# New issue orders for all five engines in a one-core transformer layer kernel

**Profiler page.** The page is one execution under the profiler, slowest core; times in us unless marked ns, Lnnn a source line. Parts: engine busy times, 40 slices in busy tenths (PEclk is TensorE's granted clock), DMA queues, the critical chain, the costliest instruction groups (busy, mean ns, idle before and its releaser), DMA issues.

```text
span 485.1 us, 10402 instructions
## 1 busy us (share of the span) xinstructions
PE 446.5 (92%) x3221; PEld 304.9 (63%) x3221; DVE 391.7 (81%) x1333; ACT 324.3 (67%) x621; POOL 350.6 (72%) x440
## 2 busy tenths in 40 slices
...
GB/s 294 144 262 237 239 131 133 152 233 88 265 143 248 149 178 134 218 261 136 213 137 239 159 200 108 261 206 87 237 132 240 156 178 180 167 139 69 46 111 47
DMA packets 51697, 84.39 MB, mean 174 GB/s; under 512 B 9400, under 2 KB 14136, under 8 KB 51640
## 3 DMA queue, kind: packets, MB, share of 16 engines
...
## 4 chain that ended last, share of the span: by engine, by line
PE 60%; DMA 12%; POOL 10%; DVE 7%; ACT 4%; SPq 3%; issue 3%; POOLq 0%; ACTq 0%; DVEq 0%
PE ps_w L572 33%; PE ps_w L582 14%; PE ps_w L669 10%; DMA xn<-x 4%; DMA q_st<-minus_max 3%; ACT probs L803 3%; DVE ps_w L898 2%; POOL xn L399 2%; POOL probs L998 2%; PE ps_w L593 2%; POOL rot L446 1%; POOL rope_t L443 1%; DVE stats L869 1%; POOL high_low L458 1%; DMA k_st<-parts_k 1%
## 5 line engine op out<-in xcount | busy, mean ns | idle before, releaser
L898 DVE CUSTOM_DVE_ANT_0 ps_w<-ps_w,cst 128x384 f32<-128x384 f32 (+3 forms) x512 | 235.3, 521 | 37.3 <-PE ps_w L582 36.8
L803 ACT ACTIVATE probs<-ps_w 128x512 f32<-128x512 f32 x320 | 172.9, 623 | 24.9 <-PE ps_w L582 17.1
L998 POOL TENSOR_SCALAR_AFFINE_SELECT probs<-probs 128x256 f32<-128x256 f32 (+1 forms) x224 | 93.3, 441 | 67.3 <-ACT probs L803 66.9
L572 PE MATMUL ps_w<-xt_hi,wgu_hi 128*128 128x512 f32 x192 | 80.9, 421 | 0.1
L669 PE MATMUL ps_w<-probs,vals 128*32 128x512 f32 (+3 forms) x1024 | 79.9, 438 | 0.9 <-POOL probs L998 0.8
L572 PE MATMUL ps_w<-xt_lo,wgu_hi 128*128 128x512 f32 x192 | 76.5, 398 | 0.0
L582 PE MATMUL ps_w<-k_st,q_st 48*128 48x384 f32 (+3 forms) x512 | 67.9, 349 | 7.6 <-DMA k_st<-parts_k 4.8
L898 DVE DVE_READ_ACCUMULATOR2_ANT row_max<- 128x1 f32 x512 | 72.1, 141 | 0.0
L582 PE MATMUL ps_w<-q_st,k_st 49*128 49x384 f32 (+3 forms) x512 | 66.4, 343 | 4.1 <-DMA q_st<-minus_max 3.7
L582 PEld LDWEIGHTS ps_w<-k_st,q_st 48*128 48x128 f32 x512 | 42.9, 190 | 32.1 <-issue 16.2
L582 PEld LDWEIGHTS ps_w<-q_st,k_st 49*128 49x128 f32 x512 | 40.9, 185 | 34.1 <-issue 16.5
...
## 6 DMA issues: line engine op xcount, KB each, us to landing
...
```

Of the source, the lines that this page charges most:

```text
L572: last = pe.matmul(dst, w, m, start=(i == 0), stop=(i == len(terms) - 1))
L803: nc.scalar.activation(probs[:, 2 * c + a, :], w_of(kind, b, i // 2, a)[:, :], ACT.Exp, scale=QSCALE).then_inc(exp_done, 1)
L898: last = nc.vector.tensor_tensor_reduce(out=ps[:, col:col + w], in0=ps[:, col:col + w], in1=cst[:, C_MASK + SEQ - w:C_MASK + SEQ], scale=1 ...
L998: nc.gpsimd.affine_select(out=v, in_=v, compare_op=ALU.is_ge, fill=0.0, base=0, pattern=[[0, n], [1, P]], channel_multiplier=-1).then_inc( ...
```

**Timings so far.**

| | us |
|---|---|
| median of 3 runs | 486.48 |
| lowest, highest | 485.88, 488.83 |
| the profiled execution's own time | 486.94 |
| its span in the trace | 485.1 |
| TensorE matmul busy | 446.5 (92%) |
| VectorE busy | 391.7 (81%) |
| GpSimd busy | 350.6 (72%) |
| ScalarE busy | 324.3 (67%) |
| mean granted TensorE clock | 0.972 |

**Reference program.**

```
xn = layernorm(x)                                  # x: (8, 512, 256)
q, k, v = xn @ wq + bq, xn @ wk + bk, xn @ wv + bv  # 16 heads of 16 channels
q, k = rope(q), rope(k)
attn = softmax(q @ k.T / sqrt(16) + causal)         # 512 x 512 a head
s = (attn @ v) @ wo + bo
h = silu(xn @ (w_gate/127).T) * (xn @ (w_up/127).T) # 768 hidden
g = silu(h @ (w_down/127).T)
return x + s * g
```

**Patch.** Only the five lists are replaced. Each engine has the same steps as before (234 on SyncE, 678 on TensorE, 617 on ScalarE, 561 on VectorE, 364 on GpSimd), in another order, and TensorE's steps take other banks. The new lists were chosen by their mean over three positions of the raster in which the TensorE clock is granted. The diff is cut here to the ends of each list; the parts between differ in the same manner, by places of a few steps.

```diff
@@ -69,143 +69,144 @@

 ORDER = {
     "sp": """
-        XL0.0 ID0.0 WL0.0 BI0.0 WL1.0 CL0.0 FL0.0 FL1.0 FL2.0 CL1.0 XL0.1 WS0.0 WS1.0 WS2.0 XL0.2 WS3.0 RL0.0 RD0.0 RD1.0 RD2.0
-        WS0.1 RD3.0 MD0.0 WS1.1 WS2.1 MD1.0 WS3.1 RD0.1 SR0.0 OW0.0 XL0.3 MD2.0 RD1.1 SR1.0 OW1.0 WS0.2 MD3.0 VR0.0 RW0.0 RD2.1
...
-        RW1.6 BR1.6 SR0.7 OW0.7 MD2.7 ST0.6 MD3.7 RL0.7 SR1.7 OW1.7 RW0.7 VR0.7 BR0.7 ST0.7
+        XL0.0 WL0.0 WL1.0 BI0.0 ID0.0 FL0.0 CL0.0 CL1.0 FL1.0 FL2.0 XL0.1 WS0.0 WS1.0 WS2.0 XL0.2 WS3.0 RL0.0 RD0.0 RD1.0 RD2.0
+        MD0.0 WS0.1 WS1.1 RD3.0 MD1.0 WS2.1 OW0.0 WS3.1 XL0.3 RD0.1 SR0.0 MD2.0 RD1.1 SR1.0 MD3.0 OW1.0 WS0.2 RW0.0 VR0.0 BR0.0
...
+        VR1.6 BR1.6 OW0.7 SR0.7 MD2.7 MD3.7 ST0.6 SR1.7 OW1.7 RW0.7 VR0.7 BR0.7 RL0.7 ST0.7
     """,
     "pe": """
-        XT0.0@0 XT1.0@1 QK0.0@2 QK1.0@3 QK2.0@4 V0.0@5 QK3.0@6 BO0.0@7 V1.0@0 MX0.0@1 XT0.1@2 XT1.1@3 QK0.1@5 QK1.1@4 QK2.1@0
-        FLAG0.0 G0.0@6 U0.0@2 G1.0@1 G2.0@3 A0.0@75 A1.0@46 A2.0@12 A3.0@37 A4.0@54 A5.0@61 A6.0@23 U1.0@0 MT0.0@7 QK3.1@5 U2.0@4
...
-        A19.7@51 B10.7@37 OP1.6@0 DN1.7@4 MT3.7@3 B11.7@67 B12.7@51 PV5.7 PV6.7 B13.7@03 PV7.7 B14.7@64 B15.7@75 B16.7@10 PV8.7@2
-        PV9.7 B17.7@36 PV10.7 B18.7@47 B19.7@51 PV11.7 PV12.7@0 PV13.7 PV14.7 PV15.7 ON2.7@3 ON3.7@6 AT1.7@4 OP0.7@7 OP1.7@5
+        XT0.0@0 XT1.0@1 QK0.0@2 QK1.0@3 QK2.0@4 QK3.0@5 BO0.0@6 V0.0@7 V1.0@0 XT0.1@1 XT1.1@2 QK0.1@3 MX0.0@7 QK1.1@1 FLAG0.0 G0.0@4
+        G1.0@5 U0.0@2 G2.0@6 QK2.1@3 A0.0@71 A1.0@04 A2.0@52 A3.0@67 A4.0@10 A5.0@45 A6.0@26 U1.0@7 MT0.0@1 QK3.1@0 U2.0@3 A7.0@14
...
+        B10.7@47 DN1.7@0 MT3.7@5 B11.7@41 B12.7@72 PV5.7 PV6.7 PV7.7 B13.7@64 B14.7@50 PV8.7@1 B15.7@72 B16.7@36 PV9.7 B17.7@45
+        PV10.7 B18.7@07 PV11.7 B19.7@23 PV12.7@6 PV13.7 PV14.7 PV15.7 ON2.7@4 ON3.7@5 AT1.7@0 OP0.7@7 OP1.7@2
     """,
     "act": """
-        WQ0.0 WQ1.0 WV0.0 WO0.0 XT0.0 XT1.0 WH0.0 WC0.0 WH1.0 WH2.0 SQ0.0 WC1.0 WC2.0 SQ1.0 HI0.0 V0.0 SQ2.0 HI1.0 HI2.0 V1.0 XT0.1
-        XT1.1 HI3.0 QK0.1 QK1.1 G0.0 HI0.1 G1.0 HL0.0 G2.0 HI1.1 QK2.1 MT0.0 HL1.0 QK3.1 HL2.0 G3.0 B0.0 B1.0 HI2.1 G4.0 B2.0 B3.0
...
-        AT1.6 DN0.7 B14.7 MT2.7 B15.7 B16.7 B17.7 B18.7 B19.7 B20.7 B21.7 DN1.7 MT3.7 B22.7 B23.7 B24.7 B25.7 B26.7 PV1.7 B27.7
-        B28.7 B29.7 B30.7 B31.7 B32.7 B33.7 B34.7 B35.7 B36.7 B37.7 B38.7 B39.7 PV2.7 PV3.7 AT0.7 AT1.7
+        WQ0.0 WV0.0 WQ1.0 XT0.0 XT1.0 WH0.0 WC0.0 WO0.0 SQ0.0 WH1.0 SQ1.0 WC1.0 WH2.0 WC2.0 HI0.0 HI1.0 HI2.0 SQ2.0 XT0.1 XT1.1 V0.0
+        HI3.0 QK0.1 QK1.1 G0.0 V1.0 G1.0 HL0.0 G2.0 HI0.1 HI1.1 QK2.1 MT0.0 HL1.0 QK3.1 B0.0 B1.0 G3.0 HL2.0 G4.0 HI2.1 B2.0 B3.0
...
+        B12.7 B13.7 DN0.7 MT2.7 B14.7 B15.7 B16.7 B17.7 B18.7 B19.7 B20.7 B21.7 DN1.7 B22.7 MT3.7 B23.7 B24.7 B25.7 PV1.7 B26.7
+        B27.7 B28.7 B29.7 B30.7 B31.7 B32.7 B33.7 B34.7 B35.7 B36.7 B37.7 B38.7 B39.7 PV2.7 PV3.7 AT0.7 AT1.7
     """,
     "dve": """
-        MS0.0 ST0.0 NM0.0 WQ0.0 NM1.0 NM2.0 NM3.0 WV0.0 XT0.0 XT1.0 WQ1.0 RP0.0 ST0.1 RP1.0 RP2.0 RP3.0 RP4.0 RP5.0 RP6.0 LO0.0
-        RP7.0 RP8.0 SQ0.0 RP9.0 LO1.0 RP10.0 MX0.0 LO2.0 XT0.1 XT1.1 RP11.0 BO0.0 LO3.0 ST0.2 G0.0 U0.0 G1.0 HL0.0 G2.0 A0.0 A1.0
...
-        A26.7 A27.7 A28.7 A29.7 A30.7 A31.7 A32.7 DN0.7 A33.7 OP0.6 A34.7 A35.7 A36.7 A37.7 A38.7 A39.7 OP1.6 DN1.7 RC0.7 ON2.7
+        ST0.0 WQ0.0 NM0.0 NM1.0 NM2.0 NM3.0 MS0.0 WV0.0 WQ1.0 XT0.0 XT1.0 RP0.0 ST0.1 RP1.0 RP2.0 RP3.0 RP4.0 RP5.0 RP6.0 RP7.0
+        RP8.0 LO0.0 LO1.0 LO2.0 XT0.1 RP9.0 RP10.0 XT1.1 RP11.0 LO3.0 SQ0.0 BO0.0 MX0.0 ST0.2 G0.0 U0.0 G1.0 HL0.0 G2.0 A0.0 A1.0
...
+        A26.7 A27.7 A28.7 A29.7 A30.7 A31.7 DN0.7 A32.7 A33.7 A34.7 A35.7 A36.7 OP0.6 A37.7 A38.7 A39.7 OP1.6 DN1.7 RC0.7 ON2.7
     """,
     "pool": """
-        MS0.0 ONE0.0 RS0.0 WO0.0 WL0.0 WL1.0 WL2.0 RS0.1 NM0.1 NM1.1 NM2.1 NM3.1 WL3.0 WL4.0 WL5.0 WL6.0 WL7.0 WL8.0 RP0.1 RP1.1 RP2.1 RP3.1 LO0.1 RS0.2 NM0.2 RP4.1
...
-        B5.7 NA1.6 B6.7 AT1.6 B7.7 AD0.6 B8.7 B9.7 B10.7 AD1.6 B11.7 B12.7 B13.7 B14.7 B15.7 B16.7 B17.7 B18.7 B19.7 NA0.7 AT0.7
+        ONE0.0 MS0.0 RS0.0 WO0.0 WL0.0 WL1.0 WL2.0 RS0.1 NM0.1 NM1.1 NM2.1 NM3.1 WL3.0 WL4.0 WL5.0 RP0.1 WL6.0 RS0.2 WL7.0 NM0.2
...
+        B15.7 B16.7 B17.7 B18.7 B19.7 NA0.7 AT0.7
     """,
 }
```

More of the change, by code:

```diff
@@ L76 @@
[L76 to L79, removed]
@@ L91 @@
[L91 to L94, removed]
@@ L95 @@
[L95 to L126, removed]
@@ new lines @@
+        G1.0@5 U0.0@2 G2.0@6 QK2.1@3 A0.0@71 A1.0@04 A2.0@52 A3.0@67 A4.0@10 A5.0@45 A6.0@26 U1.0@7 MT0.0@1 QK3.1@0 U2.0@3 A7.0@14
+        B0.0@57 G3.0@2 G4.0@0 A8.0@65 B1.0@17 B2.0@42 U3.0@3 A9.0@01 B3.0@76 G5.0@4 U4.0@2 A10.0@50 V0.1@1 U5.0@7 MT1.0@3 B4.0@45
+        A11.0@16 A12.0@03 PV0.0@4 PV1.0 PV2.0 PV3.0 A13.0@15 A14.0@60 B5.0@27 XT0.2@4 XT1.2@3 DN0.0@2 B6.0@15 A15.0@74 B7.0@63
+        QK0.2@0 MT2.0@1 A16.0@75 B8.0@64 B9.0@32 PV4.0@0 A17.0@76 A18.0@45 A19.0@31 QK1.2@2 G0.1@7 DN1.0@6 A0.1@24 B10.0@57 A1.1@31
@@ new lines @@
+        PV5.0 B11.0@25 PV6.0 PV7.0 A2.1@74 B12.0@32 B13.0@65 MT3.0@0 QK2.2@1 G1.1@3 A3.1@07 A4.1@24 B14.0@65 PV8.0@1 B15.0@06
+        B16.0@57 PV9.0 PV10.0 PV11.0 A5.1@03 B17.0@65 B18.0@27 V1.1@4 A6.1@16 B19.0@05 A7.1@32 U0.1@7 U1.1@1 MT0.1@0 G2.1@4 QK3.2@6
+        U2.1@5 A8.1@03 B0.1@27 B1.1@46 PV12.0@1 PV13.0 PV14.0 PV15.0 B2.1@03 A9.1@27 B3.1@54 G3.1@1 G4.1@6 U3.1@2 A10.1@07 B4.1@35
+        MT1.1@1 G5.1@4 U4.1@6 V0.2@3 U5.1@2 A11.1@10 A12.1@57 B5.1@43 PV0.1@6 PV1.1 PV2.1 PV3.1 B6.1@10 A13.1@43 A14.1@52 XT0.3@6
@@ new lines @@
+        XT1.3@1 DN0.1@7 A15.1@43 A16.1@60 B7.1@15 QK0.3@2 QK1.3@4 A17.1@13 B8.1@56 B9.1@20 G0.2@7 OP0.0@4 A18.1@56 A19.1@21 A0.2@03
+        OP1.0@4 MT2.1@5 DN1.1@6 PV4.1@5 B10.1@21 B11.1@70 A1.2@43 PV5.1 PV6.1 PV7.1 B12.1@21 A2.2@47 B13.1@60 G1.2@5 MT3.1@3 QK2.3@2
+        A3.2@14 A4.2@67 B14.1@35 PV8.1@2 B15.1@01 B16.1@34 PV9.1 PV10.1 PV11.1 B17.1@50 A5.2@61 B18.1@73 MT0.2@4 V1.2@2 B19.1@56
+        A6.2@04 A7.2@17 U0.2@3 G2.2@5 U1.2@0 QK3.3@6 A8.2@24 B0.2@17 PV12.1@5 PV13.1 PV14.1 PV15.1 B1.2@62 A9.2@41 B2.2@37 B3.2@05
@@ new lines @@
+        U2.2@6 G3.2@4 G4.2@2 A10.2@13 B4.2@70 G5.2@4 U3.2@5 MT1.2@7 U4.2@6 V0.3@0 U5.2@1 A11.2@37 A12.2@24 B5.2@50 PV0.2@6 PV1.2
+        PV2.2 PV3.2 A13.2@37 A14.2@52 B6.2@01 XT0.4@6 XT1.4@4 DN0.2@0 A15.2@37 B7.2@16 A16.2@54 QK0.4@2 QK1.4@3 OP0.1@1 MT2.2@6
+        B8.2@70 A17.2@52 A18.2@43 B9.2@61 PV4.2@7 A19.2@05 A0.3@62 DN1.2@1 OP1.1@4 B10.2@30 B11.2@56 A1.3@21 PV5.2 PV6.2 PV7.2
+        A2.3@32 B12.2@05 B13.2@46 MT3.2@1 G0.3@7 QK2.4@0 G1.3@3 A3.3@54 A4.3@61 B14.2@70 PV8.2@2 B15.2@37 B16.2@05 PV9.2 PV10.2
@@ new lines @@
+        PV11.2 B17.2@43 B18.2@76 A5.3@01 MT0.3@5 U0.3@2 V1.3@4 B19.2@03 A6.3@76 A7.3@14 G2.3@0 U1.3@7 QK3.4@3 U2.3@5 A8.3@61 B0.3@24
+        B1.3@37 PV12.2@0 PV13.2 PV14.2 PV15.2 B2.3@62 A9.3@14 A10.3@53 G3.3@7 G4.3@6 G5.3@1 MT1.3@2 A11.3@04 B3.3@57 B4.3@32 U3.3@6
+        U4.3@5 V0.4@0 U5.3@7 A12.3@43 B5.3@12 PV0.3@6 PV1.3 PV2.3 PV3.3 A13.3@04 B6.3@51 A14.3@23 XT0.5@7 XT1.5@5 DN0.3@0 B7.3@64
+        A15.3@12 A16.3@75 QK0.5@3 QK1.5@6 OP0.2@1 A17.3@42 B8.3@03 B9.3@75 OP1.2@6 A18.3@10 A19.3@34 A0.4@72 MT2.3@5 DN1.3@6 PV4.3@5
@@ new lines @@
+        A1.4@10 B10.3@34 B11.3@72 PV5.3 PV6.3 PV7.3 A2.4@63 B12.3@14 B13.3@07 G0.4@2 MT3.3@5 G1.4@1 QK2.5@6 A3.4@40 A4.4@25 B14.3@37
+        PV8.3@1 B15.3@64 B16.3@37 PV9.3 PV10.3 PV11.3 A5.4@02 B17.3@64 B18.3@53 MT0.4@7 V1.4@1 B19.3@06 A6.4@42 A7.4@75 U0.4@3
+        U1.4@0 U2.4@4 G2.4@6 QK3.5@1 A8.4@27 B0.4@56 PV12.3@3 PV13.3 PV14.3 PV15.3 B1.4@10 A9.4@25 B2.4@76 G3.4@3 G4.4@4 A10.4@12
+        B3.4@07 B4.4@56 U3.4@3 U4.4@1 G5.4@0 MT1.4@7 U5.4@4 V0.5@5 A11.4@72 A12.4@06 B5.4@31 PV0.4@5 PV1.4 PV2.4 PV3.4 A13.4@72
@@ new lines @@
+        B6.4@31 A14.4@04 XT0.6@5 XT1.6@6 DN0.4@3 B7.4@17 A15.4@20 A16.4@54 G0.5@6 QK0.6@1 QK1.6@2 OP0.3@7 A17.4@03 B8.4@54 B9.4@12
+        OP1.3@7 MT2.4@5 A18.4@04 A19.4@13 A0.5@65 DN1.4@2 PV4.4@7 B10.4@04 A1.5@13 B11.4@65 PV5.4 PV6.4 PV7.4 A2.5@01 B12.4@46
+        B13.4@35 G1.5@2 MT3.4@7 QK2.6@4 A3.5@06 A4.5@13 B14.4@75 PV8.4@2 B15.4@40 B16.4@75 PV9.4 PV10.4 PV11.4 A5.5@61 B17.4@40
+        B18.4@37 MT0.5@5 V1.5@2 A6.5@64 A7.5@01 B19.4@53 U0.5@7 U1.5@6 G2.5@5 QK3.6@4 A8.5@32 B0.5@01 B1.5@76 PV12.4@4 PV13.4 PV14.4
@@ new lines @@
+        PV15.4 A9.5@32 A10.5@05 B2.5@17 U2.5@4 G3.5@6 U3.5@3 G4.5@1 B3.5@27 B4.5@06 G5.5@5 U4.5@4 MT1.5@2 U5.5@1 V0.6@7 A11.5@06
+        A12.5@23 B5.5@54 PV0.5@7 PV1.5 PV2.5 PV3.5 A13.5@06 B6.5@51 A14.5@42 XT0.7@7 XT1.7@3 DN0.5@5 B7.5@10 A15.5@64 A16.5@27
+        QK0.7@3 QK1.7@6 G0.6@4 B8.5@23 A17.5@57 B9.5@61 OP0.4@0 MT2.5@5 A18.5@23 A19.5@76 A0.6@41 DN1.5@5 OP1.4@2 PV4.5@3 B10.5@07
+        B11.5@64 A1.6@12 PV5.5 PV6.5 PV7.5 A2.6@50 A3.6@71 B12.5@62 MT3.5@4 G1.6@3 QK2.7@5 B13.5@62 B14.5@07 PV8.5@4 A4.6@35
@@ new lines @@
+        PV4.6@7 DN1.6@4 A1.7@52 B10.6@16 B11.6@03 PV5.6 PV6.6 PV7.6 MT3.6@5 B12.6@16 A2.7@40 B13.6@23 G1.7@7 A3.7@15 A4.7@46
+        B14.6@20 PV8.6@3 B15.6@12 B16.6@70 PV9.6 PV10.6 PV11.6 B17.6@51 B18.6@42 A5.7@70 V1.7@6 MT0.7@5 A6.7@17 B19.6@40 A7.7@23
```

(14 more changed lines are left out.)

139 lines of the change are left out of this document (78 added, 61 removed).

**Effect.** New time over old: 1.0213, so slower.

| | before | after |
|---|---|---|
| median, us | 488.83 (5 runs, 485.88 to 493.39) | 498.53 (5 runs, 497.20 to 501.62) |
| ratio, 95% interval | | 1.0213 (1.0174 to 1.0251) |
| the profiled execution's own time | 486.94 | 501.62 |
| its span in the trace | 485.1 | 499.9 |
| mean granted clock | 0.972 | 0.967 |

The kernel before was timed again beside the new one, and its median of five runs is 488.83 us. The loss is 9.7 us by the medians. The ratio and its interval leave out slow runs (here 493.39 us), so it is not quite the quotient of the medians.

The account below looks back on a forecast made before the run. The prediction took TensorE, nearly always busy at full clock, to bound the middle, so only idle time and clock could move. Its terms: 486.5 - 0.5 (middle) + 0.6 (start) - 0.6 (end) = 486.0 us, range 481 to 491 us.

Parts of the forecast that it names:

- no change beyond 1%: Whole kernel: time stays within 1% of the kernel before, as the same steps fill the same nearly full engine; chance 0.67.
- the middle: Middle batches: TensorE is full, its waits under 1 us per batch, so -2 to +2 us, expected -0.5 us.
- The start: Batch 0's last rotation, store and reload before the first scores: about +0.6 us from later rotation steps and earlier TensorE.
- two rotation steps of VectorE: Start: RP9 and RP10 now behind XT0.1, thus on the chain to the first scores; +1.4 us.
- an earlier start of TensorE: Start: w_lo is made earlier on VectorE, so TensorE starts perhaps 0.6 us sooner.
- The end: Last batch's row sums through DRAM: copy PV1.7 one exponential earlier, TensorE does PV7.7 ahead of B13.7; -0.6 us.
- The strongest way to the other side: TensorE waits at MX0.0 for SQ0, longer half clock, middle bank waits: 492 us; slower by over 1% had chance 0.16.

**Why the prediction was wrong.**

The prediction said 486.0 us, in a range of 481 to 491, with no change beyond 1% as the likeliest case. Measured were 498.53 us against 488.83, ratio 1.0213.

**The main cause.** Two delays make up the loss: stores of row maxima that SyncE issues behind a blocked reload, and a start that came 3 us late. With both put right the kernel took 490.53 us, ratio 1.0011 (0.9967 to 1.0055), level with the kernel before. The stores come first here, the start below. SyncE issues in order, and the reload of the inverses of the row sums (BR) waits for their store (RW) to land. In the new list the store of batch 4's first row maxima (MD0.4) stands right behind BR0.3 and a four-part reload of queries and keys (RD2.4), and MD0.7 of batch 7 stands behind BR0.6. In the profile of the changed kernel MD0.4 went out 4.0 us after its maxima were ready and had landed 5.5 us after that. TensorE waited 2.3 us and then worked at half the clock. With nothing but these two stores put ahead of the two reloads, the kernel took 491.74 us, ratio 1.0057 (1.0021 to 1.0092): 0.0156 of the 0.0213 came back, some 7.6 us of 489, with an uncertainty of some 2.5 us.

The share of each store is less sure. With only the store of batch 4 put ahead the kernel took 493.89 us, ratio 1.0115 (1.0049 to 1.0180), some 4.8 us less than the changed kernel and 2.8 us more than with both, each with an uncertainty of some 3.7 us. In the changed kernel's profile TensorE waited 2.5 us in batch 7, at 442 us. SyncE's issues there (start us, us to issue, what), TensorE's waits from 424 to 452 us, and the matmul behind the wait:

```profile
437.09 0.58 SPq L541 DMA_DIRECT2D inv_rows<-inverses  x1
437.72 1.41 SPq L552 DMA_DIRECT2D q_st<-minus_max  x2
```

```profile
PE ps_w L583 <- DMA q_st<-minus_max: 2.5, 1, 2.5
```

```profile
444.52 0.49 PE L583 MATMUL ps_w<-q_st,k_st 49*128 49x512 f32 x2 [2.51 <-DMA q_st<-minus_max]
```

This store was held for only 1.4 us behind the reload, but it landed 6.8 us after its issue. In the two runs that left it in the same place (only batch 4's store ahead; only the start put back) it was held for 1.9 us, landed after 3.6 us, and TensorE did not wait. So the place alone does not make this wait, and why the landing was slow in the one profile is not shown.

**The step that failed: the middle.** The prediction gave the middle -2 to +2 us, because TensorE was busy 60.80 of 61 us there at full clock and its waits came to under 1 us a batch. By the profiles the changed kernel lost 12.4 us between the end of batch 0's exponentials and the end of batch 7's (+2.9 to +15.3 us), and by the timed runs the two stores alone were worth 7.6 us. The numbers of the prediction are right and still bound only the gain. They say that little can be won; they say nothing of what a new order can lose. A full TensorE was the outcome of deliveries that came just in time: in the kernel before, MD0.4 went out 1.2 us after its maxima and TensorE did not wait for it. The prediction did not follow a single transfer of SyncE's list through the middle.

For batch 7 the lists show the exchange: BR0.6 stood behind MD0.7 and stands ahead of it now. For batch 4 they show less: in the old list, too, BR0.3 and RD2.4 stood ahead of MD0.4, with three more steps between. What changed is the timing. The store RW0.3, for which BR0.3 waits, now stands behind a store of query parts and one of attention parts and went out 7.3 us later than before (265.51 for 258.22 us), while the maxima were ready only 3.8 us later (268.9 for 265.1 us). So BR0.3, which used to go out 5.1 us ahead of the maxima, went out 0.7 us behind them, and the reload went with it.

**The start: right place, wrong size.** Predicted was about +0.6 us, from +1.4 for two rotation steps of VectorE now behind the transposed input of batch 1, and -0.6 for an earlier start of TensorE, which add up to +0.8. Both are in the trace: the first projection started at 14.00 for 14.44 us (-0.4), and between its two steps for the transposed input of batch 1 (XT0.1 and XT1.1) VectorE lost 1.1 us. What was missed is a third term. ScalarE's cast of the output weights (WO0.0) was moved behind two long casts and ended at 16.6 us instead of 11.0; GpSimd's list takes its part of it ahead of the normalisation of batch 1, and so GpSimd stood idle. The timeline of GpSimd (start us, us, what, idle time before and what ended it), before and, below it, after the change:

```profile
11.09 1.27 POOL L1002 TENSOR_TENSOR wo_lo<-gate,wo_hi 128x512 fp32r<-128x512 f32 x1 [2.85 <-ACT wo_hi L751]
...
22.23 5.90 POOL L399 TENSOR_SCALAR xn<-xn,mean_var,rstd 128x256 f32<-128x256 f32 x4
```

```profile
16.69 1.29 POOL L1003 TENSOR_TENSOR wo_lo<-gate,wo_hi 128x512 fp32r<-128x512 f32 x1 [7.60 <-ACT wo_hi L752]
...
23.60 6.77 POOL L400 TENSOR_SCALAR xn<-xn,mean_var,rstd 128x256 f32<-128x256 f32 x4
```

The normalisation began 1.4 us later and took 0.9 us longer, so XT0.1 came 2.2 us late and XT1.1 3.3 us late. With the cast and the two rotation steps put back where they were, and nothing else, the kernel took 493.63 us, ratio 1.0074 (1.0037 to 1.0111), near 6.8 us less, which is no less than the stores gave within the uncertainty of some 2.6 us. Put back on top of the two stores it gave the 490.53 us of above: 2.2 us more than the stores alone, by intervals that overlap, and together some 9.9 us, the whole loss as far as these runs can tell. The effects are not a sum. In the profiles either edit alone also took away the fall of the clock near 310 us and the wait in batch 7, which points to the late start and the late stores bringing these about together. The runs do not say which of the two weighs more.

**The end: size as forecast.** Predicted was -0.6 us, from a copy on ScalarE (PV1.7) that goes one exponential earlier. In the profiles that copy ended 14.9 us later than before while the exponentials around it were 15.3 us late, so it gained 0.5 us. From it to the end it took 23.2 us in both. In the profiles of the edited versions of the changed kernel that last part took from 21.6 to 24.1 us, so agreement to a tenth is luck, and no run changed the end by itself.

**The strongest way to the other side** was given as a pause of TensorE at the new place of the largest-value check (MX0.0), a longer half clock and a few bank waits in the middle, 492 us. The pause was not there: TensorE waited 1.8 us for this step's input in the kernel before and not at all in the changed one; it was VectorE that waited 1.1 us for its result. Nor did the half clock last longer: in the three stretches of 12 us from 24 to 60 us the granted clock was 0.74, 0.83 and 0.59, where it was 0.72, 0.86 and 0.57. The waits in the middle were there, for stores and a load more than for banks, and the time was 6.5 us over the price.

**What the clock added.** After the idle of 2.3 us at 276 us the granted clock was 0.50 for 3.4 us, and again 3.4 us from 309.7 us. TensorE was full in the first and nearly so in the second; work at half speed for 3.4 us is 1.7 us lost, an estimate from these two durations. So about 3.4 of the 14.8 us between the profiles are clock in the middle, and 7.4 us are idle time of TensorE; the other 4 us are busy time that was not taken apart. The Trainium skill, "TensorE: Matmul & The Clock Gate", section "HAM oscillation — how this bites in real kernels", describes a kernel in which waits of about 3 to 5 us for a transfer between bursts of matmuls make each next burst start cold. The trace shows the same at 279 us after a shorter wait (2.3 us of idle, then 0.50). It is no certain price, though: after the 2.5 us of idle at 442 us the granted clock stayed at 1.00.

**What stays open.** That the new SyncE list is slow in the company of the old lists too (501.01 us, ratio 1.0212) was measured, but it lost its time at other places than the changed kernel, above all where the inverses of the row sums came late; this was not taken apart. Why the store of the inverses (RW0.3) itself went out 7.3 us later is read from the order only: it stands behind a store of maxima (MD3.3), for which SyncE waited 2.5 us, and behind two other stores. Moving it was not tried. And with the stores ahead and the start put back the kernel is level with the one before (interval 0.9967 to 1.0055), so the rest of the new lists, TensorE's order and banks among it, neither won nor lost anything that these runs could measure.
